# Input products of the LSTM in wide groups for all steps, with a weight scale of their own, in a fused LSTM and GRU kernel

### What does this kernel compute?

```python
def lstm_step(carry, xw_t):                 # xw = x @ Wx + b for all steps, Wx is 512 x 2048
    prev_h, prev_c = carry
    a = xw_t + prev_h @ Wh
    i, f, o = sigmoid(a[:, :H]), sigmoid(a[:, H:2*H]), sigmoid(a[:, 2*H:3*H])
    g = tanh(a[:, 3*H:])
    next_c = f * prev_c + i * g
    next_h = o * tanh(next_c)

def gru_step(h, x_t, prop):                 # prop: every 4th step
    comb = concat([x_t, h])
    z, r = sigmoid(comb @ Wz + bz), sigmoid(comb @ Wr + br)
    h_cand = tanh(concat([x_t, r * h]) @ Wh + bh)
    h_new = (1 - z) * h + z * h_cand
    h_next = where(prop, tanh(h_new @ Wp + bp), h_new)

x = x + lstm(x, cond);  x = x + gru(x, cond)
```

### What does the change do?

All 64 groups of input products (16 blocks of four steps, four gates) are now wide. Twelve are made before LSTM step 0, 40 behind LSTM steps 0 to 17, and twelve in steps 17 to 31, from step 18 on behind the GRU's candidate products. Each group is evicted to one of four staging buffers with its bias added and its scale taken off, stored to memory, and read back three steps ahead of its use; from step 20 on ScalarE puts the sums into PSUM behind the state products. The step-by-step products, and the sums and copies that kept them, are gone. Wx and Wh have scales of their own for every gate (eight instead of four), and the first quarter of x that is loaded has its own scale, so that its products can start before the rest of x is there. From step 18 on all steps have the order that steps from 63 on had.

```diff
-WIDE = LSTM_ROUGH
-LEAD = 5
+BLOCKS = 2048 // SEGS // BLOCK
 WIDE_COLS = BLOCK * SEGS
+FIRST_CHUNK = 1
+FIRST_BLOCKS = (0, 1, 14, 15)
+SPLIT_ORDER = FIRST_BLOCKS + tuple(range(2, 14))
+GROUPS = [(s, k) for k in range(4) for s in (0, 1)] + [(s, k) for s in range(2, BLOCKS) for k in range(4)]
+FRONT = 52
+WIDE_BANKS = (4, 5, 6)
+HEAD_GROUPS = 12
+LATE_STEPS = (17, 18, 19, 20, 22, 23, 24, 26, 27, 28, 30, 31)
...
+SPREAD_AFTER = {3: 0, 4: 2, 5: 6, 6: 7, 7: 8, 8: 9, 9: 10}
...
+X_STEPS = {0: 3, 1: 0, 2: FIRST_CHUNK}
+LATE_SPLITS = {19: 14, 22: 15}
+X_ORDER = (2, 3, 0)
...
+        def groups_at(i):
+            if i < GRU_LATE:
+                done = [HEAD_GROUPS + (FRONT - HEAD_GROUPS) * n // GRU_LATE for n in (i, i + 1)]
+                front = [*range(*done)]
+            else:
+                front = []
+            return front + [FRONT + n for n, step in enumerate(LATE_STEPS) if step == i]
...
+        def parts_of(s):
+            front = 4 * s < FRONT
+            return (front_parts if front else late_parts)[:, s % 2]
+        def stage(q):
+            return q % STAGES if q < FRONT else Y_STAGES[q % 2]
+        def stage_uses(q):
+            return sum(stage(n) == stage(q) for n in range(q + 1))
+        def stage_total(n):
+            return sum(stage(q) == n for q in range(len(GROUPS)))
+        def wide_bank(q):
+            return WIDE_BANKS[q % len(WIDE_BANKS)] if q < FRONT else gru_bank(P_)
+        def kept_at(i):
+            return kept[:, i % KEPT_RING]
...
+            load_x(FIRST_CHUNK)
             for k in range(4):
                 load(k)
+            for c in X_ORDER:
+                load_x(c)
+            for k in range(4):
                 load(4 + k)
-            load(LSTM_PIECES + EARLY_MAX[0])
+            load(LSTM_PIECES + 6)
+            by_step = kept_store.rearrange("p (t k c) -> p t k c", k=4, c=COLS)
+            def store_group(q):
+                s, k = GROUPS[q]
+                first = SPLIT_ORDER[s] * BLOCK
+                sp.wait_ge(wide_taken, q + 1)
+                sp.dma_start(by_step[:, first:first + BLOCK, k, :],
+                             staged[:, stage(q)].rearrange("p t n s -> p t (n s)")).then_inc(stored[stage(q)], 16)
+            def bring_back(i):
+                n = i % L
+                for q, (s, k) in enumerate(GROUPS):
+                    if SPLIT_ORDER[s] == n // BLOCK and i < L:
+                        sp.wait_ge(stored[stage(q)], 16 * stage_uses(q))
+                if i >= KEPT_RING:
+                    sp.wait_ge(gate_sum, 4 * (i - KEPT_RING + 1))
+                sp.dma_start(kept_at(i).rearrange("p g n s -> p (g n s)"),
+                             kept_store[:, n * KEPT:(n + 1) * KEPT]).then_inc(x_back[i % KEPT_RING], 16)
+            for q in range(7):
+                store_group(q)
...
+            for i in range(STEPS + 1):
+                if i + 3 < LSTM_STEPS:
+                    bring_back(i + 3)
+                for q in groups_at(i):
+                    store_group(q)
...
             def lstm_wide(q):
-                b, k = divmod(q, 4)
-                pe.wait_ge(wide_ready, b + 1)
-                if q < 4:
+                s, k = GROUPS[q]
+                pe.wait_ge(wide_ready, s + 1)
+                if q < 8:
                     pe.wait_ge(wx_low, k + 1)
+                if q < FRONT:
+                    if q >= len(WIDE_BANKS):
+                        pe.wait_ge(wide_taken, q - len(WIDE_BANKS) + 1)
+                elif q == FRONT:
+                    pe.wait_ge(max_read, SCALES)
                 else:
-                    pe.wait_ge(wide_taken, q - 3)
+                    pe.wait_ge(wide_taken, q)
...
-                                ins = mm(ps[:, 4 + k, m * WIDE_COLS:(m + 1) * WIDE_COLS],
+                                ins = mm(ps[:, wide_bank(q), m * WIDE_COLS:(m + 1) * WIDE_COLS],
                                          part(lstm_x(LSTM_ORDER[k]), w)[:, n * D + m * P:n * D + (m + 1) * P],
-                                         wide_parts[:, b % 2, n, part_of_x, :], start=m == n == w == part_of_x == 0,
+                                         parts_of(s)[:, n, part_of_x, :], start=m == n == w == part_of_x == 0,
                                          stop=m == n == N - 1 and w == part_of_x == 1)
                 ins.then_inc(wide_mm, 1)
-            def lstm_x_products(i):
-                pe.wait_ge(x_ready, i - LSTM_ROUGH + 1)
-                for k, g in enumerate(LSTM_ORDER):
-                    pe.wait_ge(gate_sum, 4 * (i - 1) + k + 1)
-                    if lstm_keeps(i - 1):
-                        pe.wait_ge(x_taken, 4 * (i - 1 - LSTM_ROUGH) + k + 1)
-                    fast_product(g, lstm_x(g), x_parts[:, i % 2], True, lstm_keeps(i), False).then_inc(x_mm, 1)
+            def lstm_late(i):
+                propagated = max(0, (i - GRU_LATE) // CHUNK)
+                for q in groups_at(i):
+                    if propagated:
+                        pe.wait_ge(p_sum, propagated)
+                    lstm_wide(q)
...
-                    if lstm_keeps(i):
-                        pe.wait_ge(x_summed, 4 * (i - LSTM_ROUGH) + k + 1)
-                    if lstm_kept(i):
-                        pe.wait_ge(x_kept, 4 * (i - FIRST_KEPT) + k + 1)
-                    fast_product(g, lstm_h(g), h_parts, i < LSTM_WARM or lstm_kept(i), True, lstm_rough(i)).then_inc(gate_mm, 1)
+                    if not lstm_rough(i):
+                        pe.wait_ge(x_kept, 4 * (i - LSTM_ROUGH) + k + 1)
+                    fast_product(g, lstm_h(g), h_parts, True, True, lstm_rough(i)).then_inc(gate_mm, 1)
...
+            for q in range(HEAD_GROUPS):
+                lstm_wide(q)
+                for n, behind in SPREAD_AFTER.items():
+                    if behind == q:
+                        max_spread(n)
+            for i in range(GRU_LATE):
+                if i:
+                    lstm_h_products(i)
+                if i == SCALE_STEP:
+                    max_spread(GRU_WEIGHTS)
+                for q in groups_at(i):
+                    lstm_wide(q)
+            pe.wait_ge(wg_low, GRU_PIECES)
+            pe.wait_ge(gru_bias, 1)
+            gru_x_products(0, (R_, Z_))
+            for i in range(GRU_LATE, STEPS + 1):
+                for _ in lstm_at(i):
+                    lstm_h_products(i, (0, 1))
+                for g in gru_at(i):
+                    gru_x_products(g, (C_,))
+                for g in propagated_at(i):
+                    gru_p(g)
+                for _ in lstm_at(i):
+                    lstm_h_products(i, (2, 3))
                 for g in gru_at(i):
                     gru_rz(g)
-                if i:
-                    for _ in lstm_at(i):
-                        lstm_h_products(i)
+                for g in gru_at(i + 1):
+                    gru_x_products(g, (R_, Z_))
                 for g in gru_at(i):
                     gru_c(g)
-                if i == SCALE_STEP:
-                    pe.wait_ge(wide_taken, (SCALE_STEP + LEAD) // 4 * 4)
-                    max_spread(5)
-                if i == SCALE_STEP + 1:
-                    pe.wait_ge(max_read, 6)
-                if i + LEAD < WIDE:
-                    lstm_wide(i + LEAD)
-                if lstm_alone(i + 1):
-                    lstm_x_products(i + 1)
-                for g in gru_at(i):
-                    if gru_prop(g):
-                        gru_p(g)
-                if i + 1 == GRU_LATE:
-                    pe.wait_ge(wg_low, GRU_PIECES)
-                    pe.wait_ge(gru_bias, 1)
-                for g in gru_at(i + 1):
-                    gru_x_products(g)
+                lstm_late(i)
...
             def wide_take(q):
-                b, k = divmod(q, 4)
+                s, k = GROUPS[q]
                 g = LSTM_ORDER[k]
-                first = b % 2 * BLOCK
+                own = int(SPLIT_ORDER[s] not in FIRST_BLOCKS)
                 act.wait_ge(wide_mm, q + 1)
-                if q < 4:
-                    act.wait_ge(bias_made, k + 1)
-                if b >= 2:
-                    act.wait_ge(x_stored, 16 * (b - 1))
-                    act.wait_ge(gate_sum, 4 * BLOCK * (b - 1))
+                if stage_uses(q) > 1:
+                    act.wait_ge(stored[stage(q)], 16 * (stage_uses(q) - 1))
                 for m in range(N):
                     ins = nc.scalar.activation(
-                        shared[:, first:first + BLOCK, k, m, :],
-                        ps[:, 4 + k, m * WIDE_COLS:(m + 1) * WIDE_COLS].rearrange("p (t s) -> p t s", t=BLOCK),
-                        ACT.Identity, bias=bias[:, g * N + m:g * N + m + 1])
+                        staged[:, stage(q), :, m, :],
+                        ps[:, wide_bank(q), m * WIDE_COLS:(m + 1) * WIDE_COLS].rearrange("p (t s) -> p t s", t=BLOCK),
+                        ACT.Identity, scale=x_sum_back[:, own, k:k + 1], bias=bias_raw[:, g * N + m:g * N + m + 1])
                 ins.then_inc(wide_taken, 1)
...
```

(132 more changed lines are left out.)

419 lines of the change are left out of this document (173 added, 246 removed).

### What did one profiled run look like?

How to read it: one execution, slowest core, us unless ns; L and a number is a source line. 1 busy time by engine, 2 the same in 40 slices (tenths; PEclk the granted TensorE clock), 3 DMA queues, 4 the chain that set the end, 5 groups by cost and what they waited for, 6 DMA issues and landing times.

```text
span 1171.3 us, 76276 instructions; the slowest of 8 cores (1157.6 to 1171.3 us)
## 1 busy us (share of the span) xinstructions
PE 1081.2 (92%) x35287; PEld 1070.1 (91%) x35287; DVE 860.6 (73%) x2343; ACT 439.1 (37%) x1234; POOL 256.3 (22%) x573
## 2 busy tenths in 40 slices
PE   0499969999999999999999999999999999999994
PEld 0499969999999999999999999999999999999994
DVE  5987888877777765566655666687778887887784
ACT  2564863342333222222222222344444444444441
POOL 1010012112111212222222222222222222223221
PEclk9999979999999999999999999999999999999997
DMA  8742110000000010000000000011111111111100
GB/s 277 264 156 93 44 39 22 32 22 32 23 22 23 31 50 4 5 13 4 13 5 13 13 5 14 23 40 41 31 41 40 38 34 33 38 40 32 32 13 14
DMA packets 15015, 50.07 MB, mean 43 GB/s; under 512 B 1888, under 2 KB 1888, under 8 KB 11616
## 3 DMA queue, kind: packets, MB, share of 16 engines
q1 hardware_dynamic: 14688, 45.11, 11.7%
HBM read 30.43 MB, written 14.68 MB: 39 GB/s over the span
## 4 chain that ended last, share of the span: by engine, by line
PE 84%; DVE 9%; issue 3%; ACT 3%; DMA 1%; SPq 0%; DVEq 0%; ACTq 0%
PE ps L481 81%; PE ps L498 2%; DVE piece_max L1048 2%; DVE arena L1077 2%; DMA xs<-in_x 1%; ACT gates L726 1%; ACT arena L691 1%; DVE pre L1177 1%; DVE pre L1159 1%; DVE cell L1203 0%; ACT tanh_c L726 0%; ACT shared L719 0%; DVE prop_parts L1307 0%; DVE ps L1159 0%; DVE g_both L1159 0%
## 5 line engine op out<-in xcount | busy, mean ns | idle before, releaser
L481 PE MATMUL ps<-x_parts,arena 128*128 128x64 f16 (+1 forms) x13504 | 419.8, 192 | 7.6 <-issue 3.4
L481 PEld LDWEIGHTS ps<-x_parts,arena 128*128 128x128 f16 x13504 | 404.1, 98 | 10.6 <-issue 6.7
L481 PE MATMUL ps<-h_parts,arena 128*128 128x64 f16 (+1 forms) x11968 | 372.1, 191 | 10.1 <-DVE h_parts L1230 3.9
L481 PEld LDWEIGHTS ps<-h_parts,arena 128*128 128x128 f16 x11968 | 356.6, 98 | 12.9 <-issue 6.2
L1159 DVE TENSOR_REDUCE g_both<-ps 128x128 f32<-128x384 f32 (+1 forms) x286 | 153.5, 538 | 161.2 <-PE ps L481 157.8
L1159 DVE TENSOR_REDUCE pre<-ps 128x128 f32<-128x384 f32 x336 | 182.5, 553 | 41.7 <-PE ps L481 40.4
L726 ACT ACTIVATE gates<-pre,back_half 128x128 f32<-128x128 f32 x312 | 125.2, 401 | 226.9 <-DVE pre L1159 193.8
L726 ACT ACTIVATE g_both<-g_both,back_half 128x128 f32<-128x128 f32 x176 | 70.6, 402 | 300.3 <-DVE g_both L1159 300.3
L481 PE MATMUL ps<-g_parts,arena 128*128 128x64 f16 (+1 forms) x4592 | 149.6, 192 | 9.2 <-issue 4.2
L481 PEld LDWEIGHTS ps<-g_parts,arena 128*128 128x128 f16 x4592 | 140.2, 98 | 10.8 <-issue 5.1
L923 POOL TENSOR_TENSOR keep<-za,shared 128x128 f32<-128x128 f32 x66 | 32.1, 487 | 310.5 <-ACT za L774 310.5
(11 more groups left out here) (110 smaller groups left out, 913.7 us busy)
## 6 DMA issues: line engine op xcount, KB each, us to landing
arena<-in_weights SPq DMA_DIRECT2D x15, 1024.0 KB, 19.8
shared<-kept_store SPq DMA_DIRECT2D x40, 256.0 KB, 2.7
kept_store<-shared SPq DMA_DIRECT2D x5, 1024.0 KB, 4.1
kept_store<-shared SPq DMA_DIRECT2D x20, 256.0 KB, 2.4
xs<-in_x SPq DMA_DIRECT2D x4, 1024.0 KB, 11.8
out<-shared SPq DMA_DIRECT2D x16, 256.0 KB, 2.0
h_raw<-in_h SPq DMA_DIRECT2D x1, 2.0 KB, 1.7
bias_raw<-in_biases SPq DMA_DIRECT2D x1, 16.0 KB, 3.0
```

What stands on the lines that cost most here:

```text
L481: ins = mm(slots(b)[:, 1:1 + parts, m, :], part(piece, w)[:, n * D + m * P:n * D + (m + 1) * P], state[:, n, 0:parts, :], start=first and ...
```

### How long did it take before?

| | before |
|---|---|
| time, median of 3 runs | 1171.35 us (1170.5 to 1180.41) |
| span of the profiled execution, slowest core | 1171.3 us (cores: 1157.6 to 1171.3) |
| its mean granted TensorE clock | 0.983 |
| PE busy | 1081.2 us, 92%, 35287 matmuls |
| PE weight loads busy | 1070.1 us, 91% |
| DVE / ACT / POOL busy | 860.6 / 439.1 / 256.3 us |
| chain that ended last | PE 84%, DVE 9%, issue 3%, ACT 3%, DMA 1% |
| wide groups, 128 columns | 1280 matmuls, 81.3 us busy |
| matmuls of the x operands of both layers, 64 and 32 columns | 13504, 419.8 us busy |
| bytes moved | 50.07 MB, mean 43 GB/s |

### What happened to the run time?

Run time went down by 2.6%.

The changed kernel takes 1143.45 us (1141.87 to 1144.95) where the kernel before takes 1172.73 on the same chip: a ratio of 0.9738, 95% interval 0.9704 to 0.9773, some 30 us less. The forecast was 1130, its range 1112 to 1152.

The account below looks back on a forecast made before the run. TensorE was taken to bound the kernel wherever the change acts, with slack only in the head. Head 240 + rest 873 + slower steps 7 + GRU waits 12 = 1132, with the clock 1130 us; range 1112 to 1152.

Parts of the forecast that it names:

- the head had room: Before the first GRU step at about 172 us, TensorE's groups and rough LSTM steps make only 99 us.
- the head becomes TensorE's: From the first group near 23.5 us, TensorE's 53 groups and 17 rough steps, 190 + 27 us, fill the head.
- The forecast of that start: First wide group starts near 23.5 us instead of 38.7, after the first chunk of x arrives at 9.1 us.
- The length of the head: Stretch before the first GRU step: it comes at about 240 us instead of 172.
- The rest: After the first GRU step: 999 us, minus 165, plus 39 for 11 late groups, 873 us; added waits 7 and 12.
- the bonus for the clock: Granted clock, 0.67 from 160 to 180 us, should stay up in the busier head: 1132 becomes 1130 us.
- The waits of the GRU's rough steps: Twelve rough steps: reset gate's way to candidate product, about 2.5 us, covered by 1.2 us; 17 us against 5 before.
- another place than I had named: In the GRU's rough steps, the wait was placed ahead of the candidate product, covered by only 48 short matmuls.
- steps 32 to 63 run as the later ones did: LSTM steps 32 to 63 take 30.2 ns per matmul instead of 29.5, about 7 us more.
- The strongest way to the slower side: Groups' memory trip and ScalarE evictions hold up every rough step by 2 to 3 us; no head gain, 1185 us.

### Why was the prediction right, and where single steps missed?

**Main cause, shown.** The change makes the kernel 30 us faster (ratio 0.9738) because TensorE's work moved from steps where TensorE is full into a head where it was idle. The head is everything up to the GRU's first product; a wide group is 64 matmuls of 128 columns, one gate of four steps. The work itself hardly shrank: 5632 matmuls of 64 columns at 29.4 ns (165 us) went, 44 wide groups at 3.58 us (158 us) came, 8 us less. The head took 33 of those groups, 118 us of work, and grew by 84 us only, from 163.5 to 247.6 us. The missing 34 us are 29 us of idle time that was used up and 5 us by which the same matmuls ran faster (granted clock 1.00 instead of 0.93). The later stretches lost 126 us of work and became 115 us shorter, so 11 us came back: 5 us as idle time, 6 us as matmuls that took longer. -8 - 34 + 11 = -31 us, the difference of the two spans (1171.3 and 1140.5). Of the 6 us most is in the eleven groups that stand in the GRU's first steps (TensorE's wide matmuls from 247.6 to 475.9 us: 44.3 us busy for 39.4 us of work):

```profile
247.60:475.90 228.30, 44.32 (x707) 42.50 (x704) 0.98 0.16 44
```

The change also took sums off VectorE (busy 822.7 instead of 860.6 us) and gave the weights of each gate scales of their own; no run has either alone.

**That the head had room** was said from a count: 99 us of TensorE work in its first 172 us. It was right. With seven eighths of the wide matmuls taken out of the kernel before (62.6 us) it became only 3.5 to 7 us shorter (one run), and in its head VectorE was busy 110 of 124.7 us while TensorE waited 2.2 to 3.3 us per step for the LSTM's state: VectorE and the LSTM's chain set the pace there.

**That the head becomes TensorE's** was right too. With the first wide group of the changed kernel held back by 18.2 us (and ScalarE's evictions and the small matmuls for the maxima reordered to fit), it took 1162.6 us, 18.4 us more by the ratios. So the early start, from the scale of the first quarter of x and the scales of single weights, is worth some 16 us of the 30 (an estimate: 23.0 us instead of 38.7, paid one for one); without it half of the gain would be gone. The forecast of that start, 23.5 us, missed by half a microsecond.

**The length of the head was mis-sized.** It was forecast as growing from 172 to 240 us; it grew from 163.5 to 247.6. Two terms: what was read from the chain of waits as the first GRU step at 172 us was the second (its gates, at 171.91; the first input products stand at 163.45). And the new head has 53 groups and 17 rough LSTM steps, those of 64 short matmuls (217 us together), plus what I had left out: the first group took 6.28 us instead of 3.58 (98 ns for a matmul instead of 56), the waits after it add up to 4.2 us (3.0 of them with no releaser named, 1.0 for an eviction), and the small matmuls that spread the maxima to some 0.7. 23.0 + 216.8 + 2.7 + 4.2 + 0.7 = 247.4. The slow first group is most likely the clock, though the recorded clock of the stretch reads 1.00. TensorE had idled before it; it first made 10 to 13 matmuls in a microsecond and then, by 30 us, 22, with the DMA engines as full as before (so it was not the loads). The first group of the kernel before took 5.92 us, and there the recorded clock was 0.84 from 40 to 60 us. The Trainium skill, page "TensorE: Matmul & The Clock Gate", Part 1, says that the throttled state is the default and that activity releases it; the matmuls of this first group agree, the recorded clock does not. The 2 us taken off because "the clock should stay up in the busier head" were half right: over the head it rose from 0.93 to 1.00, over the run from 0.983 to 0.990, but the first group still paid, and the dip moved with the GRU's first steps (0.83 from 250 to 270 us).

**The rest came out as forecast by luck: two errors cancel.** Forecast: 892 us behind the first GRU product (873 of work, 19 of added waits and slower steps); measured: 892.9. The work was 882, since the start of the first GRU step had been read 8.4 us late, and what was added about 11. So of the 10.5 us between the forecast of 1130 and the span of 1140.5, 7.6 are the head, 2 the bonus for the clock and 1 the rest. The waits of the GRU's rough steps (its first twelve, with one f16 part of each operand instead of two) had been put at 17 us against 5 before; they were 10, twelve times 0.8 us. TensorE's waits from 247.6 to 475.9 us in the changed kernel:

```profile
PE ps L551 <- DVE g_both L1241: 10.0, 12, 1.2
PE ps L551 <- DVE prop_parts L1383: 0.9, 3, 0.3
PE ps L551 <- ACT ps L821: 0.3, 2, 0.2
```

One such wait on TensorE's timeline, with the two groups behind it:

```profile
252.22 1.06 PE L551 MATMUL ps<-x_parts,arena 128*128 128x32 f16 x32 [0.86 <-DVE g_both L1241]
253.13 0.55 PE L551 MATMUL ps<-rh_parts,arena 128*128 128x32 f16 x16
253.53 5.36 PE L573 MATMUL ps<-arena 128*128 128x128 f16 x64
```

The rows show another place than I had named. TensorE does not stop before the candidate product, it stops earlier, before the next step's input products, until VectorE has summed the reset gate out of the PSUM bank that they go to; when these 32 matmuls are through, the candidate's operand (rh_parts) is ready. The wide group behind it took 5.36 us instead of 3.58 here, in a stretch with a granted clock of 0.83.

**That steps 32 to 63 run as the later ones did** was right: 180/5895 = 30.5 ns per matmul, and the later steps of the kernel before take 180/5891, the same, from 800 to 980 us. The price was read from too short a stretch (30.2 ns); at 30.5 it is some 10 us instead of 7. But the prediction treated as a small cost what was the condition of the whole gain. The step's order had changed with the products. With the old order put back in steps 32 to 62 alone, all else as changed, the kernel took 1190.1 us, 49 us more than the change and 1.5% more than the kernel before: a plain step then waits 0.68 us for the GRU's state and every fourth one 3.5 us, some 44 us in all, and the granted clock over these steps is 0.96. The other way round, three quarters of the narrow products (124 us) taken out of the kernel before without touching its order brought only 70 us, where I had expected 108 to 119. In the old order these products covered the way from the candidate to the next state; in the new one the LSTM's state products do. The order is not all of it: by the profiles (which differ by 78 us) 46 us were missing in that run, 31 of them ahead of the end of step 39, where VectorE was busy 0.86 of the time, and 15 behind it. In the changed kernel VectorE is busy 0.69 of the stretch up to step 39 (157.5 of 228.3 us), as the sums that kept the narrow products are gone. What each of the two is worth there, no run separates.

**The strongest way to the slower side**, that the trip of the sums to memory and back or the evictions on ScalarE hold up the rough steps, did not come: ScalarE was busy 557 instead of 439 us, 72.8 instead of 50.1 MB were moved, and of TensorE's waits 1.0 us in the head and 0.3 us in the list above name ScalarE. It was not far off in the first 50 us: ScalarE stood 8.6 us, until 50.2, for the store of an early group to land while x and the weights were loading, and TensorE's 1.0 us (at 51.86) came of that.

**The late groups** are the twelve made in LSTM steps 17 to 31. With all of them moved ahead of the GRU the kernel took 1155.1 us, 11 us more; so a place behind the candidate products is better than one in the head. Of these 11 us, 6 can be seen up to step 39 (a wait of 2.4 us that hangs on the last eviction, and 3.6 us of longer waits and a lower clock, 0.95 instead of 0.98, in the steps up to 39); the other 5 lie where the program is the same and profiles vary by 5 us, and stay open. With seven eighths of the late matmuls left out (37.6 us) the kernel is 27 to 28 us shorter, so most of a late group's time is paid for where it stands.

**Why a wide group is a little cheaper.** 3.58 us for 64 matmuls is 55.9 ns for 128 columns, two narrow ones take 58.8. The Trainium skill, page "TensorE: Matmul & The Clock Gate", section "Wait — 56ns, not 53.3ns?", puts a fixed cost of about 2.5 ns on every matmul beside its columns at the higher clock; the two prices here differ by 2.9 ns, in agreement. By this alone the change would be worth 8 us of the 30.

### What carries over to other kernels?

When work can be moved, count TensorE's work in each stage against the stage's length: in a stage where another engine sets the pace it costs next to nothing until the room is used up (62.6 us of it cost 3.5 to 7 here), and from then on each group costs its full time, as does each microsecond by which the stage starts late. Before taking work out of a full stage, look at what it stands between: matmuls that do not hang on the recurrence are also cover. Taken out here without a new order of the step, and with VectorE's sums left in, more than 40% of their time came back as waits and as a lower clock. In the new kernel the old order of 31 steps alone cost 49 us. For a forecast, find the milestones of both programs by the operands of single rows, not by the merged pieces of a chain; a mistaken first step cost 8 us in this one.

### What did the runs show of the hardware?

- A wait can cost more than itself, though not each time. Behind eight waits of 3.5 to 3.8 us the next 96 matmuls took 4.90 us at most, more than 2.96 five times and 2.96 three times; the granted clock over the steps with these waits was 0.96. Waits of 0.3 us every fourth step left it at 1.00. Short waits among little work lowered it too: 0.83 from 250 to 270 us, where no wait was over 1.2 us.
- The recorded clock can miss a slow start: the first 64 wide matmuls of the changed kernel took 98 ns each, the later ones 56, under a recorded clock of 1.00.
- 64 stores with 512 contiguous bytes per step and partition, and 104 read-backs of 256 KB, with 151 GB/s over the head in all, held TensorE up little: 1.0 us of its waits in the head is for an eviction, 3.0 us have no releaser named. From issue to landing a store and a read-back took 2.8 us each (medians of the run), in the first 120 us 4.2 and 5.6 us.
